# Last feed-forward layer of a decoder block pair: the second low-rank adapter added in PSUM instead of in a second weight matrix

### Which function is being tuned?

```
x = x + tanh(g_xattn[0]) * cross_attention_0(layernorm(x), ctx)
x = x + tanh(g_ffn[0])   * mixture_of_experts(layernorm(x))
x = x + tanh(g_xattn[1]) * cross_attention_1(layernorm(x), ctx, bias, mask)
x = x + tanh(g_ffn[1])   * adapter_ffn(layernorm(x))

adapter_ffn(h):                      # 128 -> 512 -> 128, rank 16, two adapters k = 0, 1
  out = 0
  for k in 0, 1:
    z_k  = h @ wi.T + (h @ A[idx_k].T) @ B[idx_k].T
    out += top_k_values[k] * (relu(z_k) @ wo.T)
```

### Which lines change?

One set of products instead of two. Only adapter 0 is folded into the weights (`weff`, one matrix). Each step's base product z_0 is taken through its relu straight out of its bank, and then the difference of the two adapters is added to that same bank, which makes it z_1. The difference has rank 32: `low_up(c)` multiplies xnT of a chunk by the stacked A matrices `lup` (the 32 columns repeated four times, so that the result `uS` stands in each of the four groups of 32 partitions), ACT copies it out of PSUM (`u_evac`), and `low_down(c)` runs four products of 32 rows, one in each row group, into four banks. The rows of `ldn` (the B matrices) have the sign of adapter 1 minus adapter 0; DVE multiplies the signs in once.

The relus of z_0 are dealt out: even steps on DVE (`relu_first`), odd steps on ACT (`relu0`, with a scale from an SBUF column). All relus of z_1 stay on ACT and the mix stays on DVE. A small DVE routine (`mix_weights`, four instructions on single columns, in the expert loop) makes the scales. SP issues 17 DMAs in place of the two adapter DMAs: one for `lor`, eight for `lup` (128 rows of 64 B each), eight for `ldn` (16 rows of 512 B). The attention's last residual (`add_out(1, 3)`, `out_stats(1, 3)`) moves ahead of the first relu on DVE. All four `last_residual` stand at the end of DVE's list.

```diff
+        Z_BANK = (1, 2, 5, 6, 3, 4, 1, 2)
+        U_BANK = 0
+        DN_BANK = (7, 5, 6, 0)
# SP
+            ids = [sp.value_load(...) for k in range(TOPK)]
+            sp.dma_start(lor, lora[bass.ds(ids[0], 1), :, :]...).then_inc(d_lora, 16)
             for k in range(TOPK):
-                i = sp.value_load(tki[0:1, k:k + 1], min_val=0, max_val=E - 1)
-                sp.dma_start(lor[32 * k:32 * k + RANK, :], lora[bass.ds(i, 1), :, :]...)
+                o = RANK * ((k + 1) % 2)
+                for g in range(FB1):
+                    sp.dma_start(lup[:, g, o:o + RANK], lorat[...]).then_inc(d_low, 16)
+                    sp.dma_start(ldn[32 * g + o:32 * g + o + RANK, :], lora[...]).then_inc(d_low, 16)
# ACT
+            def relu0(s):
+                act.wait_ge(s_z, s + 1)
+                if s >= FB1:
+                    act.wait_ge(s_h1, s - FB1 + 1)
+                act.activation(r0[:, s % FB1, :], bank[Z_BANK[s]][:, :], ACT.Relu, scale=mix2[:, 1:2])
             def relu1(s):
-                act.wait_ge(s_z, s + 1)
+                act.wait_ge(s_z1, s + 1)
                 if s >= 2:
                     act.wait_ge(s_h1, s - 1)
+            def u_evac(c):
+                act.wait_ge(s_u, c + 1)
+                act.activation(uS[:, c, :], bank[U_BANK][:, :], ACT.Copy).then_inc(s_ue, 1)
                     oT_evac_last(1)
-                    relu1(0)
                     normalise(q, 2)
-                    relu1(1)
+                    relu0(1)
                     xnT_evac(q, 2)
-                    relu1(2)
                     normalise(q, 3)
+                    relu0(3)
+                    u_evac(0)
                     xnT_evac(q, 3)
-            for s in range(3, CH * FB1):
+            for s in range(2):
+                relu1(s)
+            u_evac(1)
+            for s in range(2, FB1):
+                relu1(s)
+            for s in range(FB1 + 1, CH * FB1, 2):
+                relu0(s)
+            for s in range(FB1, CH * FB1):
                 relu1(s)
# DVE
                     mean_rstd(q, 2)
-                    step(0)
                     add_out(1, 3)
                     out_stats(1, 3)
-                    step(1)
+                    step(0)
                     mean_rstd(q, 3)
+                    step(2)
+            def relu_first(s):      # waits s_z, and s_h1 from s = 4 on
+                dve.tensor_scalar(r0[:, s % FB1, :], bank[Z_BANK[s]][:, :], 0.0, mix2[:, 1:2], ALU.max, ALU.mult)
+            def mix(s):             # waits s_r0 or s_r0a, and s_r1
+                dve.scalar_tensor_tensor(out=h1T[:, f, cols(c)], in0=r1[:, s % 2, :], scalar=mix2[:, 2:3],
+                                         in1=r0[:, f, :], op0=ALU.mult, op1=ALU.add)
+                if j == 2:
+                    mix_weights()
-            for k in range(TOPK):   # two additions of 128x512
-                dve.tensor_tensor(weff[:, k, :], bank[4 + k][:, :], wf1[:, 0:F1], ALU.add)
+            dve.wait_ge(d_low, 32 * TOPK * FB1)
+            dve.tensor_scalar(ldn[:, :], ldn[:, :], cst[:, SGN:SGN + 1], None, ALU.mult)
+            dve.tensor_tensor(weff, bank[4][:, :], wf1[:, 0:F1], ALU.add)
-            for s in range(2, CH * FB1):
-                ffn1_step(s)
-                if s == 6:
-                    last_residual(0)
-            for a in range(1, PIECES):
+            mix(0)
+            mix(1)
+            relu_first(4)
+            mix(2)
+            mix(3)
+            relu_first(6)
+            for s in range(FB1, CH * FB1):
+                mix(s)
+            for a in range(PIECES):
                 last_residual(a)
# PE
                     step(1)
+                    step(2)
                     xn_transpose(q, 2)
-                    step(2)
                     step(3)
+                    low_up(0)
                     xn_transpose(q, 3)
+            def base_up(s):         # one product; from s = 6 on waits s_r1
+                mm(bank[Z_BANK[s]][:, :], weff[:, f * P:(f + 1) * P], xnT[:, cols(c)]).then_inc(s_z, 1)
+            def low_up(c):
+                mm(bank[U_BANK][:, :], lup[...], xnT[:, cols(c)]).then_inc(s_u, 1)
+            def low_down(c):
+                pe.wait_ge(s_ldn, 1)
+                pe.wait_ge(s_ue, c + 1)
+                pe.wait_ge(s_r0, 2 * c + 2)
+                pe.wait_ge(s_r0a, 2 * c + 2)
+                for f in range(FB1):
+                    g = slice(32 * f, 32 * f + 32)
+                    mm(bank[Z_BANK[FB1 * c + f]][:, :], ldn[g, :], uS[g, c, :], first=False).then_inc(s_z1, 1)
-            for s in range(FB1, CH * FB1 - 1):
-                ffn1_up(s)
-            ffn1_down(0)
-            ffn1_up(CH * FB1 - 1)
+            low_down(0)
+            low_up(1)
+            for s in range(FB1, CH * FB1):
+                base_up(s)
+            ffn1_down(0, (0,))      # waits s_h1 for 4 mixes
+            low_down(1)
+            ffn1_down(0, (1,))
             for a in range(1, PIECES):
                 ffn1_down(a)        # piece 2 waits s_h1 block by block
```

More of the change, by code:

```diff
@@ L54 @@
 REG, JP = HM + HG, HM + HG + E
-CONST_COLS = JP + 16
+SGN = JP + 16
+CONST_COLS = SGN + 1
 BO0, BO1, GATES, TOPV = 0, D, 2 * D, 2 * D + 4
@@ L68, in mid_bcast, with build @@
     return bass.AP(ap.tensor, ap.offset, dims[:1] + [[0, n]] + dims[1:])
-def build(nc, x_in, ctx_in, att0, att1, consts, constb, rows, shared, rgu, rdn, ffn1, lora, topi,
+def build(nc, x_in, ctx_in, att0, att1, consts, constb, rows, shared, rgu, rdn, ffn1, lora, lorat, topi,
           bias, mask, tok_ids, empty_in, out):
@@ L118, in build @@
         QT = sb("QT", [P, T])
-        lor = QT[:, 0:D + F1]
+        lor = QT[0:RANK, 0:D + F1]
+        lup = sb("lup", [P, FB1, 2 * RANK])
+        ldn = sb("ldn", [P, P])
+        mix2 = sb("mix2", [P, 4])
         oT = sb("oT", [P, T])
@@ L138, in build @@
         h1T = big[:, 0:FB1 * T].rearrange("p (f t) -> p f t", f=FB1)
[L139 to L141 removed]
+        r0 = big[:, FB1 * T:FB1 * T + 4 * TC].rearrange("p (a t) -> p a t", a=4)
+        r1 = big[:, FB1 * T + 4 * TC:FB1 * T + 6 * TC].rearrange("p (a t) -> p a t", a=2)
+        uS = big[:, FB1 * T + 6 * TC:FB1 * T + 8 * TC].rearrange("p (a t) -> p a t", a=2)
+        weff = wgu[:, 0:F1]
         eq = sb("eq", [P, TILES, E])
@@ L182, in build @@
         d_xs = [sem(f"d_xs{i}") for i in range(SLOT_TILES)]
+        d_low = sem("d_low")
+        s_u, s_ue, s_ldn, s_z1, s_r0, s_r0a, s_mix = map(
+            sem, ("s_u", "s_ue", "s_ldn", "s_z1", "s_r0", "s_r0a", "s_mix"))
         s_wo = sem("s_wo")
@@ L275, in _ @@
             sp.wait_ge(s_So, PAIRS)
+            ids = [sp.value_load(tki[0:1, k:k + 1], min_val=0, max_val=E - 1) for k in range(TOPK)]
+            sp.dma_start(lor, lora[bass.ds(ids[0], 1), :, :].rearrange("a r n -> (a r) n")).then_inc(d_lora, 16)
             for k in range(TOPK):
-                i = sp.value_load(tki[0:1, k:k + 1], min_val=0, max_val=E - 1)
-                sp.dma_start(lor[32 * k:32 * k + RANK, :], lora[bass.ds(i, 1), :, :].rearrange("a r n -> (a r) n"))\
-                    .then_inc(d_lora, 16)
+                o = RANK * ((k + 1) % 2)
+                for g in range(FB1):
+                    sp.dma_start(lup[:, g, o:o + RANK], lorat[bass.ds(ids[k], 1), :, :].rearrange("a d r -> (a d) r"))\
+                        .then_inc(d_low, 16)
+                    sp.dma_start(ldn[32 * g + o:32 * g + o + RANK, :],
+                                 lora[bass.ds(ids[k], 1), :, D + g * P:D + (g + 1) * P].rearrange("a r n -> (a r) n"))\
+                        .then_inc(d_low, 16)
             sp.wait_ge(s_row, 1)
@@ L525, in score_tanh @@
                 act.activation(th[:, w], lmax[:, w], ACT.Tanh, scale=0.5).then_inc(s_th, 1)
+            def relu0(s):
+                act.wait_ge(s_z, s + 1)
+                if s == 1:
+                    act.wait_ge(s_mix, 1)
+                if s >= FB1:
+                    act.wait_ge(s_h1, s - FB1 + 1)
+                act.activation(r0[:, s % FB1, :], bank[Z_BANK[s]][:, :], ACT.Relu, scale=mix2[:, 1:2]).then_inc(s_r0a, 1)
             def relu1(s):
-                act.wait_ge(s_z, s + 1)
+                act.wait_ge(s_z1, s + 1)
                 if s >= 2:
                     act.wait_ge(s_h1, s - 1)
-                act.activation(r1[:, s % 2, :], bank[UP_BANKS[s % 3][1]][:, :], ACT.Relu).then_inc(s_r1, 1)
+                act.activation(r1[:, s % 2, :], bank[Z_BANK[s]][:, :], ACT.Relu).then_inc(s_r1, 1)
+            def u_evac(c):
+                act.wait_ge(s_u, c + 1)
+                act.activation(uS[:, c, :], bank[U_BANK][:, :], ACT.Copy).then_inc(s_ue, 1)
             def score_evac(n):
@@ L905, in shared_step, with mix_weights @@
                                              in1=bank[up][:, :], op0=ALU.mult, op1=ALU.mult).then_inc(s_shh, 1)
-            def ffn1_step(s):
+            def relu_first(s):
+                dve.wait_ge(s_z, s + 1)
+                if s >= FB1:
```

(82 more changed lines are left out.)

9 lines of the change are left out of this document (4 added, 5 removed).

### What does the profiler show before the change?

The page is one execution under the profiler, slowest core; times in us unless marked ns, Lnnn a source line. Parts: engine busy times, 40 slices in busy tenths (PEclk is TensorE's granted clock), DMA queues, the critical chain, the costliest instruction groups (busy, mean ns, idle before and its releaser), DMA issues.

```text
span 165.5 us, 4223 instructions
## 1 busy us (share of the span) xinstructions
PE 149.2 (90%) x1568; PEld 100.6 (61%) x1568; DVE 119.1 (72%) x328; ACT 84.4 (51%) x184; POOL 81.3 (49%) x99
## 2 busy tenths in 40 slices
PE   7789889998998979999998998877999989989993
PEld 2155558686854467899995433335677666534792
DVE  0599986997578791876773096996899975787551
ACT  3269978878355521444440234148778695552110
POOL 7286964881448776056767223574966631010000
PEclk9999999999999999999999999999999999999999
DMA  4999999997101115644300130000000000000012
GB/s 143 298 426 401 289 261 239 257 202 166 26 0 37 51 49 113 132 77 89 73 12 14 34 97 0 0 2 4 0 4 2 4 0 4 0 0 0 18 48 65
DMA packets 19702, 15.04 MB, mean 91 GB/s; under 512 B 3509, under 2 KB 18231, under 8 KB 19426
## 3 DMA queue, kind: packets, MB, share of 16 engines
q1 hardware_dynamic: 18370, 13.17, 32.1%
q0 software_dynamic: 736, 1.07, 2.1%
q10 hardware_dynamic: 576, 0.53, 1.0%
HBM read 7.78 MB, written 6.91 MB: 89 GB/s over the span
## 4 chain that ended last, share of the span: by engine, by line
PE 56%; DVE 20%; ACT 12%; issue 5%; DMA 3%; POOL 1%; SPq 0%; ACTq 0%; POOLq 0%; DVEq 0%
PE pair L1001 24%; PE bank L1001 23%; PE bank L1085 4%; ACT big L552 3%; DMA xr<-x_in 3%; ACT xn L472 3%; ACT Pe L547 2%; DVE Sa L716 2%; DVE Sa L739 2%; DVE st L674 2%; PE bank L1051 2%; PE bank L1111 1%; DVE xr L971 1%; DVE Sx L901 1%; DVE mx L718 1%
## 5 line engine op out<-in xcount | busy, mean ns | idle before, releaser
L348 POOL TENSOR_TENSOR Sx<-Sa,mx 128x512 f32<-128x512 f32 x22 | 23.0, 1046 | 15.7 <-ACT Pe L547 6.7
L322 POOL TENSOR_TENSOR rstd<-ve,nhalf 128x2 f32<-128x2 f32 x16 | 11.6, 724 | 29.7 <-DVE ve L680 29.5
L547 ACT ACTIVATE Pe<-Sx 128x512 f32<-128x512 f32 x32 | 19.7, 631 | 5.3 <-POOL Sx L348 4.8
L552 ACT ACTIVATE big<-bank 128x512 f32<-128x512 f32 x32 | 18.0, 595 | 6.3 <-PE bank L1085 6.1
L430 POOL DMA_INDIRECT routed_rows<-big x15 | 14.7, 979 | 13.0 <-DVE big L962 8.0
L1085 PE MATMUL bank<-cst,Pe 128*128 128x128 f32 x128 | 18.4, 279 | 1.4 <-ACT Pe L547 1.2
L1085 PEld LDWEIGHTS bank<-cst,Pe 128*128 128x128 f32 x128 | 14.0, 141 | 7.1 <-ACT Pe L547 3.7
L1001 PE MATMUL bank<-Vx,big 128*64 128x18 f32 x448 | 15.6, 212 | 2.0 <-ACT big L552 2.0
L1001 PEld LDWEIGHTS bank<-Vx,big 128*64 128x64 f32 x448 | 14.2, 138 | 5.0 <-ACT big L552 5.0
L1001 PE MATMUL pair<-Kx,QT 32*64 32x256 f32 x256 | 12.9, 399 | 1.9 <-DVE Sa L739 1.4
L472 ACT ACTIVATE xn<-xr,nmr,rstd 128x128 f32<-128x128 f32 x22 | 9.9, 487 | 6.3 <-DVE nmr L686 6.1
(11 more groups left out here) (160 smaller groups left out, 311.2 us busy)
## 6 DMA issues: line engine op xcount, KB each, us to landing
sorted_rows<-empty SPq DMA_DIRECT2D x1, 4752.0 KB, 29.4
wgu<-rgu SPq DMA_DIRECT2D x1, 2048.0 KB, 10.7
wdn<-rdn SPq DMA_DIRECT2D x1, 1024.0 KB, 14.3
big<-sorted_rows SPq DMA_DIRECT2D x15, 66.0 KB, 2.0
ctxT<-ctx_in SPq DMA_DIRECT2D x2, 256.0 KB, 4.4
xr<-x_in SPq DMA_DIRECT2D x2, 256.0 KB, 5.0
wf<-ffn SPq DMA_DIRECT2D x1, 512.0 KB, 5.9
Kx<-KT SPq DMA_DIRECT2D x16, 32.0 KB
```

The costliest lines, as they stand in the source:

```text
L322: pool.tensor_tensor(rstd[:, w], ve[:, w], nhalf[:, w], ALU.pow).then_inc(s_pow, 1)
L348: pool.tensor_tensor(Sx[:, hh, :].rearrange("p (h k) -> p h k", h=HH), Sa[:, (2, n % 2)[hh], :].rearrange("p (h k) -> p h k", h=HH), last_ ...
L547: act.activation(Pe[:, u % 3, :], Sx[:, hh, :], ACT.Exp).then_inc(s_exp, 1)
L552: act.activation(PT[:, 4 * hh:4 * hh + 4, cols(n, P)], bank3(T_BANK[hh], 4), ACT.Copy).then_inc(s_pt, 1)
```

### How fast was the old version?

| | |
|---|---|
| median of 3 runs | 167.54 us (166.9 to 167.64) |
| the profiled execution | 167.28 us, of which the span of its instructions is 165.5 us |
| PE busy | 149.2 us, 90% of the span |
| DVE, ACT, POOL busy | 119.1, 84.4, 81.3 us |
| granted TensorE clock | 1.00 of full speed, the whole span |
| share of the chain that ended last | PE 56%, DVE 20%, ACT 12% |

### Faster or slower?

New time over old: 0.985, so faster.

The changed kernel takes 165.27 us (median of 5 runs, 164.75 to 169.18) against 167.54 to 167.64 before: a ratio of 0.985, with an interval of 0.981 to 0.989, so some 2.5 us less. Measured twice more beside the kernel before it gave 0.988 (0.984 to 0.992) and 0.985 (0.981 to 0.989). Forecast was 164.5, so 165.27 is 0.8 above it and just under the 165.3 up to which the prediction's main case reaches; a second median of the same kernel is 165.41, a third 164.77.

A forecast was written before the change was run, and what follows sets the result against it. The prediction took PE passes to bound the last layer. Passes of -3.04 and waits of +0.27 gave -2.8 us, from 167.28 to a forecast of 164.5; the expert layer's residual counted 0. Range 163.6 to 166.2, main case 163.9 to 165.3.

The forecast's parts named there:

- the prediction's main case: Whole kernel: the forecast 164.5 us holds, within 163.9 to 165.3; given 69%.
- The bound: Last layer, from base 0 on: limited by the number of PE passes; net 3.04 us of passes removed.
- The price of low_down: Four 32-row products in four row groups on PE: 1.06 us each, between bounds of 0.86 and 3.44.
- the two-group row: Earlier trace's pair of 512-column adapter products in two row groups: 1.06 us to the next product, not 1.72.
- The serial rival: In low_down, row groups run one after the other: 3.44 us each, 169.3 in all; chance 5%.
- The waits: PE in the tail: 0.77 ahead of low_down(0) plus 0.25 at piece 2, 1.02 us against 0.75 idle and start-up before.
- The walk: Tail followed through the engines' lists in order, timing each wait: down pieces end at 159.65, last residual at 159.95.
- Piece 2: Third down piece on PE, near the end: waits some 0.25 us for mix(7), which ends at 156.7.
- The expert layer's residual: DVE, ahead of the second attention: still starts at 96.36 as its data lands then; gain 0, other bound 0.65 us.
- Costs taken as hidden: Signs into ldn, seventeen SP DMAs (11.1 us more) and mix_weights (0.8): all cost 0, covered by idle or waits.
- Evacuations as the bound: Tail: three PE hand-overs each come one ACT passage (0.60) later, 1.8 us goes back, 166.3; chance 13%.
- A clock that falls in the new idle: PE clock in the tail: a form of the no-gain rival, new waits eating the passes, 167.3 us; chance 4%.

The follow-up runs named there:

- fullrow: Changed kernel with each low_down as four products over all 128 rows, zeros for other groups, so they run one after the other; 169.69 us, ratio 1.014 to before.
- undealt: Changed kernel with all eight first relus on DVE instead of every second one on ACT; 165.86 us, ratio 0.989 to the kernel before.
- a_after: The changed kernel run again unaltered, its profile with a lowered clock between 112 and 120 us; 165.41 us, ratio 0.988 to the kernel before.
- b_reorder: Kernel before, with only the attention's last residual and statistics ahead of DVE's first step, and piece 3's mean_rstd ahead of step 1; 167.33 us, ratio 1.000.

### Why was the prediction right, step by step?

**The bound** was PE's passes: right. 3.04 us less of passes gave a tail shorter by 2.23, and putting 4.88 of passes back (fullrow) cost 4.24.

**The price of low_down**, taken from the two-group row: 1.06 forecast, 1.07 measured, but this is the distance to the next start, in the row and in the tail alike. What stands behind a low_down loses a further 0.1, which that row could not show: the whole price is some 1.17. The serial rival would have come true without the row groups; fullrow is its price, 169.69 against the 169.3 given for it.

**The waits** are the term that was mis-sized. Forecast: the tail 2.8 shorter, 1.02 of new waits. Measured: 2.23. Relative to base 0, low_down(0) starts 6.06 after it (5.96 forecast), the first down tile 11.53 (11.32), low_down(1) 12.56 (12.24) and the last residual 20.61 (20.09). Three terms make up the 0.5.

- *Hand-overs from ACT to PE.* The walk had 0.05 from the end of an ACT instruction to the product that waits for it. PE starts low_down(0) 0.10 behind the end of U's copy (145.47) and low_down(1) 0.14 behind the end of relu0(7) (151.24 + 0.69 = 151.93), so 0.10 is lost ahead of the first, and the down tile ahead of the second takes 1.03 where the walk had 0.92 and eight such instructions alone take 0.89. This is not a cost of switching into the row-split form: fullrow has no such switch, and its tile takes 1.03 too (154.45 to 155.48).
- *Behind each low_down* 0.1 is lost, as said: 0.2 in all. This belongs to the price of low_down.
- *Piece 2* waits 0.42, not 0.25: the hand-over of the two buffers for r1 between DVE and ACT was not in the walk.

Against these, the last residual starts 1.99 behind the start of piece 3, where the walk had 2.08. The idle ahead of low_down(0) is as given: the marked 0.60 counts from the modelled end of the transposes at 144.97; counted as the prediction did, from 0.22 behind their start at 144.56, it is 0.79 against 0.77.

**The expert layer's residual.** I took 0, with 0.65 as the bound; 0.37 in the profile shown, between 0 and 0.6 in others. Taking the landing of one execution for a fixed point was the mistake, though the range allowed for it; the second attention then started earlier, which the prediction had named as a sign of being wrong. It set off part of the mis-sized waits: that the execution shown took 164.71 against a forecast of 164.5 is luck, since the tail gained 0.5 less than forecast and the residual 0.37 more. So is the median's place 0.03 under 165.3; the mechanism does not hang on it.

**Costs taken as hidden** were hidden. SP is through with its DMAs at 52.0 (52.6 forecast), still waits 6.6 for the row table and starts the gathers at 61.67, before and after. The 52.0 itself is two errors that cancel: the first of the 17 starts at 42.83, 2.8 later than before, and they follow each other at 0.55 instead of 0.74. The four instructions of mix_weights show no cost: the weight sum that stands behind them on DVE starts at 95.02, before at 95.11.

**The rivals.** Evacuations as the bound: not as the change stands, but undealt shows that they are close: with the four dealt-out relus back on DVE, 1.05 goes back. A clock that falls in the new idle did not come: the falls seen lie at 134 to 144 us (the profile taken with the result) and at 112 to 120 (a_after), ahead of that idle. The reorder I had not priced alone; b_reorder shows that it is nothing by itself. That all four last residuals moved to the end of DVE's list was not tested alone; the stretch behind the last one is as long as before.

### What carries over to other kernels?

Four products of rank 32 cost a third of their passes here (1.17 instead of 3.51), because they could run in separate row groups into separate banks. For the price, look for a row in the same trace with two groups at once: take its distance to the next product, not its length, and add what that next product loses. When passes go, walk through every engine's list in order: the waits that come are set by what stands ahead in a list, as b_reorder's idle on ACT shows. And where a consumer needs only some columns of a product, have the last producer make those columns first: together with two more buffers this took out the whole wait of 0.42 in piece 2.

### What did the runs show of the hardware?

One low_down (four fp32 products of 32 rows and 512 columns, in four row groups) takes 1.07 to the next start, and the product behind it 0.10 more than elsewhere (0.96; in fullrow, where no row-split form goes before it, 0.85). Together that is some 1.17, against 0.86 for a single product and 3.51 for the four one after the other. A product that waits for another engine starts 0.10 (U's copy) to 0.14 (relu0(7)) behind the end of the instruction that it waits for. The 64 KB of expert rows on ACT's queue took 2.3 to 3.1 from issue to landing in the eight profiles with one sum, which moved the start of their reader to as late as 96.49.
